# Router work moved between the attention batches of a fused attention and expert kernel

### What does this kernel compute?

```python
h = _layernorm(x) * (1 + ca) + sa
q, k, v = h @ Wq + bq, h @ Wk + bk, h @ Wv + bv
scores = where(causal, q @ k.T / sqrt(128), -1e30)
e = exp(scores - max(scores))          # one maximum for a batch
x = x + ga * (e / sum(e)) @ v          # one sum for a batch
h = _layernorm(x) * (1 + cb) + sb
topv, topi = top_k(h @ gate_w + gate_b, 2)
probs = softmax(topv)
# an expert: y = silu(((h @ w1 + b1) * (h @ w2 + b2)) @ wg + bg) @ w3 + b3
x = x + gb * sum(probs[k] * y[topi[k]] for k in range(2))
```

### What was edited?

In the third and fourth batch the router products of the batch two before it, and the turning back of its normed rows, are put behind the first quarter of the scores; before, they stood between later steps. The turning of normed rows for the router follows the value products directly. On VectorE the router's logits, top two and membership come ahead of the batch's score maximum, and probabilities and positions follow (in the fourth batch ahead of the maximum as well). The first two ranks leave the value products: one stands between the two projections of the third batch, the other behind the scores of the fourth. The top two and their indices lie in PSUM in place of SBUF. The first norm of the fourth batch goes from GpSimd to ScalarE, and ScalarE's order is written out. The first tile's up product comes ahead of the second tile's turn and the last ranks. Smaller parts are left out here: the bank in which each product lies, and the waits that guard the reuse of banks.

```diff
@@ -65,6 +65,8 @@
         scores_ps = psum[:, 4:7, :].rearrange("p a n -> p (a n)")
         tiny = 320
         rs2 = psum[:, 3, T - 2 * NB:T].rearrange("p (a n) -> p a n", a=2)
+        topv = psum[:, 7, 0:J * E].rearrange("p (j e) -> p j e", e=E)
+        topf = psum[:, 7, J * E:J * E + J * K2].rearrange("p (j k) -> p j k", k=K2)
 
         ident = sb("ident", [P, P])
         ident_bf = sb("ident_bf", [P, P], BF16)
@@ -548,7 +549,6 @@
             weights_lo(0)
             refine1(2, B, 3)
             normalise1(2)
-            normalise1(3)
             for b in range(2):
                 row_to(b)
             for n in range(1, 2 * NCH):
...
+            def normalise1(b):
+                act.wait_ge(norm1_step, 7)
+                act.wait_ge(xt_ps_ready, b - 1)
+                for j in range(J):
+                    n = b * J + j
+                    ins = ac(xn[:, b % 2, j], x[:, b, j], ACT.Identity, bias=nmr[:, 0, n:n + 1],
+                             scale=rstd[:, 0, n:n + 1])
+                ins.then_inc(xn3_ready, 1)
+
...
-            for b in range(B + 1):
-                if b == 2:
-                    weights_hi(7)
-                if b >= 2:
-                    h2t_take(b - 2)
-                if b >= 1:
-                    guess2(b - 1)
-                if b == 1:
-                    weights_hi(4)
-                if b + 1 < B:
-                    qk_round(b + 1, 0)
-                    qk_round(b + 1, 1)
-                if b < B:
-                    exps(b)
-                if b == 0:
-                    weights_hi(2)
-                if b + 2 < B:
-                    ht_take(b + 2)
-                if b == 0:
-                    weights_hi(3)
-                if b == 1:
-                    weights_hi(5)
-                if b >= 2:
-                    h2_take(b - 2)
-                    gap_exp(b - 2)
-                if b >= 1:
-                    normalise2(b - 1)
-                if b == 1:
-                    weights_hi(6)
-            h2t_take(B - 1)
+            qk_rounds(1)
+            exps(0)
+            weights_hi(2)
+            ht_take(2)
+            weights_hi(3)
+            normalise1(3)
+            guess2(0)
+            weights_hi(4)
+            qk_rounds(2)
+            exps(1)
+            weights_hi(5)
+            normalise2(0)
+            ht_take(3)
+            h2t_take(0)
+            weights_hi(6)
+            guess2(1)
+            h2_take(0)
+            weights_hi(7)
+            gap_exp(0)
+            qk_rounds(3)
+            exps(2)
+            normalise2(1)
+            h2t_take(1)
+            guess2(2)
+            h2_take(1)
+            gap_exp(1)
+            exps(3)
+            normalise2(2)
+            h2t_take(2)
+            guess2(3)
+            h2_take(2)
+            gap_exp(2)
+            normalise2(3)
+            h2t_take(3)
             xt_round(0)
-            h2_take(B - 1)
+            h2_take(3)
             xt_round(1)
-            gap_exp(B - 1)
+            gap_exp(3)
@@ -847,31 +863,31 @@
             def logits_begin(b):
                 dve.wait_ge(logits_ps_ready, b + 1)
                 blocks = slice(b * J, b * J + J)
-                vec.tensor_tensor(logits[:, blocks], psum[:, gate_in(b), 0:J * E].rearrange("p (j e) -> p j e", e=E),
+                vec.tensor_tensor(logits[:, blocks], psum[:, turned2_in(b), 0:J * E].rearrange("p (j e) -> p j e", e=E),
                                   gate_b[:].unsqueeze(1).to_broadcast([P, J, E]), ALU.add).then_inc(logits_ready, 1)
                 dve.wait_ge(logits_ready, b + 1)
-                for n in range(b * J, b * J + J):
-                    ins = vec.max(topv[:, n], logits[:, n])
+                for j in range(J):
+                    ins = vec.max(topv[:, j], logits[:, b * J + j])
                 done(ins)
-                vec.tensor_tensor(gap[:, blocks], topv[:, blocks, 1], topv[:, blocks, 0], ALU.subtract) \
-                    .then_inc(gap_ready, 1)
-                for n in range(b * J, b * J + J):
-                    ins = vec.max_index(topi[:, n], topv[:, n], logits[:, n])
+                done(vec.tensor_copy(gap[:, blocks], topv[:, :, 0]))
+                vec.tensor_tensor(gap[:, blocks], topv[:, :, 1], gap[:, blocks], ALU.subtract).then_inc(gap_ready, 1)
+                for j in range(J):
+                    ins = vec.max_index(topi[:, b * J + j], topv[:, j], logits[:, b * J + j])
                 ins.then_inc(topi_ready, 1)
 
             def logits_end(b):
                 blocks = slice(b * J, b * J + J)
                 dve.wait_ge(topi_ready, b + 1)
-                done(vec.tensor_copy(topf[:, blocks], topi[:, blocks, 0:K2]))
+                done(vec.tensor_copy(topf[:], topi[:, blocks, 0:K2]))
                 if b == 0:
                     dve.wait_ge(iota_ready, 1)
                 done(vec.tensor_tensor(chosen[:, blocks],
                                        iota_f[:, 0:E].unsqueeze(1).unsqueeze(1).to_broadcast([P, J, K2, E]),
-                                       topf[:, blocks].unsqueeze(3).to_broadcast([P, J, K2, E]), ALU.is_equal))
-                vec.tensor_tensor(member[:, b, 1:J + 1], chosen[:, blocks, 0], chosen[:, blocks, 1], ALU.add) \
-                    .then_inc(member_ready, 1)
-                dve.wait_ge(member_ready, 2 * b + 1)
+                                       topf[:].unsqueeze(3).to_broadcast([P, J, K2, E]), ALU.is_equal))
                 with nc.allow_low_precision("counts of at most 136 are whole numbers that bf16 holds"):
+                    vec.tensor_reduce(member[:, b, 1:J + 1], chosen[:, blocks].rearrange("p j k e -> p j e k"),
+                                      AX_X, ALU.add).then_inc(member_ready, 1)
+                    dve.wait_ge(member_ready, 2 * b + 1)
                     vec.tensor_reduce(member[:, b + 1, 0], member[:, b, 0:J + 1].rearrange("p n e -> p e n"),
                                       AX_X, ALU.add).then_inc(member_ready, 1)
 
@@ -986,62 +1002,60 @@
                 dve.wait_ge(x_loaded[b], 16)
             variances(0, range(2 * J, NB), var1_ready)
             dve.wait_ge(small_loaded, 64)
-            for b in range(B + 2):
-                if b < B:
-                    dve.wait_ge(scores_ready, b + 1)
-                    vec.reduce_max(mx[:], scores_ps[:, 0:SCORES], AX_X).then_inc(mx_ready, 1)
-                if 1 <= b < B:
+            for b in range(B):
+                if b >= 2:
+                    logits_begin(b - 2)
+                    logits_end(b - 2)
+                if b == 3:
+                    probs(1)
+                    positions(1)
+                dve.wait_ge(scores_ready, b + 1)
+                vec.reduce_max(mx[:], scores_ps[:, 0:SCORES], AX_X).then_inc(mx_ready, 1)
+                if b == 2:
+                    probs(0)
+                    positions(0)
+                if b >= 1:
                     refine2_begin(b - 1)
-                if b < B:
-
-                    dve.wait_ge(mx_t_ready, b + 1)
-                    vec.reduce_max(gmx[:], psum[0:1, 6, tiny:tiny + P], AX_X).then_inc(gmx_ready, 1)
-                if 1 <= b < B:
+                dve.wait_ge(mx_t_ready, b + 1)
+                vec.reduce_max(gmx[:], psum[0:1, 6, tiny:tiny + P], AX_X).then_inc(gmx_ready, 1)
+                if b >= 1:
                     refine2_end(b - 1)
-                if b < B:
-                    dve.wait_ge(gmx_bc_ready, b + 1)
-                    vec.tensor_scalar(nbias[:], psum[:, 6, tiny:tiny + 1], -SCALE, None, ALU.mult) \
-                        .then_inc(nbias_ready, 1)
+                dve.wait_ge(gmx_bc_ready, b + 1)
+                vec.tensor_scalar(nbias[:], psum[:, 6, tiny:tiny + 1], -SCALE, None, ALU.mult) \
+                    .then_inc(nbias_ready, 1)
                 if b == 0:
                     v_take(0)
-                if b < 2:
+                if b + 1 < B:
                     v_take(b + 1)
-                if b >= 2:
-                    logits_begin(b - 2)
-                if b == B:
-                    refine2_begin(B - 1)
-                    refine2_end(B - 1)
-                if b >= 2:
-                    logits_end(b - 2)
-                if b == 2:
-                    v_take(B - 1)
-                if b == B + 1:
-                    expert.load(0)
-                    xt_rest(0)
-                    xt_rest(1)
-                if b < B:
-                    dve.wait_ge(total_ready, b + 1)
-                    vec.reciprocal(rinv[:], psum[:, 6, tiny:tiny + 1]).then_inc(rinv_ready, 1)
-                if b >= 2:
-                    probs(b - 2)
-                    positions(b - 2)
-                if b == B - 1:
+                if b == 3:
                     first_tiles_begin()
-                if b == B:
                     first_tiles_end()
-                if b < B:
-
-                    dve.wait_ge(rinv_ready, b + 1)
-                    dve.wait_ge(pv_ready, b + 1)
```

(124 more changed lines are left out.)

### What did one profiled run look like?

The page is one execution under the profiler, slowest core; times in us unless marked ns, Lnnn a source line. Parts: engine busy times, 40 slices in busy tenths (PEclk is TensorE's granted clock), DMA queues, the critical chain, the costliest instruction groups (busy, mean ns, idle before and its releaser), DMA issues.

```text
span 187.6 us, 4486 instructions
## 1 busy us (share of the span) xinstructions
PE 157.8 (84%) x1027; PEld 130.1 (69%) x1027; DVE 133.9 (71%) x470; ACT 120.0 (64%) x308; POOL 111.3 (59%) x161
## 2 busy tenths in 40 slices
PE   3989999997778366899999999999999999999300
PEld 1535666766567253688799999999999999998100
DVE  1878555578785846788767778888887887774584
ACT  6165849885281616167778878888888888887300
POOL 7167999992777787776435554555444444444800
PEclk9999999999988555579999999999999999999955
DMA  4995956995111125433231221112211651040065
GB/s 144 222 309 171 271 167 197 337 386 186 46 57 59 43 71 115 103 114 101 56 88 56 56 45 54 54 57 59 56 50 46 172 176 30 28 142 16 7 176 159
DMA packets 30383, 21.96 MB, mean 117 GB/s; under 512 B 3194, under 2 KB 29189, under 8 KB 30358
## 3 DMA queue, kind: packets, MB, share of 16 engines
q1 hardware_dynamic: 26502, 16.65, 31.1%
q0 software_dynamic: 2272, 4.24, 6.9%
q10 hardware_dynamic: 1584, 0.79, 1.4%
HBM read 15.78 MB, written 6.34 MB: 118 GB/s over the span
## 4 chain that ended last, share of the span: by engine, by line
PE 61%; DVE 10%; SPq 9%; DMA 8%; issue 6%; ACT 3%; POOL 2%; POOLq 0%; DVEq 0%
PE psum L1350 8%; PE psum L1192 5%; PE psum L1220 5%; PE psum L1381 4%; PE psum L1383 4%; PE psum L1382 4%; PE psum L1127 4%; PE psum L1128 4%; PE psum L1129 4%; PE psum L1371 4%; PE psum L1362 4%; PE psum L1161 3%; SPq L417 2%; SPq L421 2%; DMA wmod<-in_L_wmod_dram 2%
## 5 line engine op out<-in xcount | busy, mean ns | idle before, releaser
L561 POOL DMA_INDIRECT y_rows<-y,xg x39 | 45.3, 1162 | 46.1 <-ACT y L733 45.1
L544 POOL DMA_INDIRECT xs_rows<-rows,pos_i x32 | 31.1, 972 | 12.8 <-issue 9.2
L944 DVE TENSOR_TENSOR h2t<-psum,rec 128x512 f32<-128x512 f32 x39 | 27.0, 692 | 15.0 <-PE psum L1129 14.9
L1381 PE MATMUL psum<-rec,zt_hi 128*128 x78 | 25.8, 331 | 0.1
L1350 PE MATMUL psum<-rec,st 128*128 x156 | 23.7, 275 | 0.6 <-ACT st L741 0.6
L487 POOL TENSOR_TENSOR rec<-raw,rec 128x256 fp32r<-128x256 f32 x32 | 22.2, 734 | 1.0 <-ACT rec L635 1.0
L1383 PE MATMUL psum<-rec,zt_hi 128*128 x78 | 22.2, 284 | 0.0
L1382 PE MATMUL psum<-rec,zt_lo 128*128 x78 | 22.2, 284 | 0.0
L745 ACT ACTIVATE ht<-psum 128x256 f32<-128x256 f32 x39 | 15.0, 384 | 10.0 <-PE psum L1383 9.6
L1350 PEld LDWEIGHTS psum<-rec,st 128*128 128x128 f32 x156 | 20.6, 191 | 0.8 <-issue 0.8
L1127 PE MATMUL psum<-rec,xt 128*128 x39 | 19.8, 507 | 1.4 <-DVE h2t L944 1.4
(11 more groups left out here) (191 smaller groups left out, 362.1 us busy)
## 6 DMA issues: line engine op xcount, KB each, us to landing
xg<-xs_rows SPq DMA_DIRECT2D x39, 65.0 KB, 1.9
raw<-in_L_ffn_w_dram SPq DMA_DIRECT2D x8, 256.0 KB, 4.4
raw<-in_L_ffn_wg_dram SPq DMA_DIRECT2D x4, 512.0 KB
rec<-in_L_ffn_b_dram SPq DMA_DIRECT2D x2, 1024.0 KB, 6.9
raw<-y_rows SPq DMA_DIRECT2D x3, 512.0 KB, 4.3
x<-in_L_attn_x_dram SPq DMA_DIRECT2D x4, 256.0 KB, 4.3
rec<-in_L_ffn_w_dram SPq DMA_DIRECT2D x2, 512.0 KB, 6.5
rec<-in_L_ffn_bg_dram SPq DMA_DIRECT2D x1, 1024.0 KB, 10.1
```

Source lines behind the costliest of these rows:

```text
L544: nc.gpsimd.indirect_dma_start(xs_rows, bass.IndirectOffsetOnAxis(pos_i[:, n:n + 1].bitcast(U32), axis=0), rows[:, b % 2, j, k], None).the ...
L561: nc.gpsimd.indirect_dma_start(y_rows, bass.IndirectOffsetOnAxis(xg[:, t % XR, AT_TO:AT_TO + 1].bitcast(U32), axis=0), y[:, t % YR], None, ...
L944: vec.tensor_tensor(x12[:], psum[:, UP], b12, ALU.add).then_inc(m_x12, 1)
L1381: mm(acc, hi, w_hi, start=False, stop=False, skip_group_check=True)
```

### How long did it take before?

| what | before |
|---|---|
| median of 3 runs | 189.81 us (188.76 to 190.13) |
| the profiled execution: its time, its span | 189.34 us, 187.6 us |
| TensorE busy, share of the span | 157.8 us, 84% |
| VectorE busy | 133.9 us, 71% |
| ScalarE busy | 120.0 us, 64% |
| GpSimd busy | 111.3 us, 59% |

### Did it help?

Change in run time: +1.8%.

| what | before | after |
|---|---|---|
| median | 189.97 us (188.76 to 190.32, 4 runs) | 192.99 us (191.62 to 194.29, 4 runs) |
| the profiled execution: its time, its span | 189.34 us, 187.6 us | 193.11 us, 191.4 us |
| residual of the second batch starts | 34.52 us | 34.53 us |
| residual of the third batch starts | 46.36 us | 48.34 us |
| residual of the fourth batch starts | 58.89 us | 63.47 us |

The changed kernel takes 1.0176 times as long, 95% interval 1.0135 to 1.0217: it is 3.0 us slower. The last four rows of the table are start times in the two traces (the residual is VectorE's addition of the attention to x). They place the loss. Up to the second batch nothing moved. The third batch costs 1.97 us more (13.81 for 11.84 from residual to residual), the fourth 2.60 more (15.13 for 12.53), and the way from there to the first tile 0.89 less (12.33 for 13.22).

What follows compares the result with a forecast made beforehand. VectorE's chain through an attention batch was taken to set the time. Plus 1.8, plus 0.8, plus 1.0 and minus 1.2 made plus 2.4 us, taken as 2.2 for possible hiding: 192.0 us, range 188.6 to 194.3.

Steps and rivals of the forecast that it cites:

- three stages of its sum: Fourth batch plus 1.8 us, third batch plus 0.8, stretch behind the attention plus 1.0 and minus 1.2; together plus 2.4.
- The fourth batch's maximum, said to start 3.3 us later: Fourth batch on VectorE: 3.80 us of router work ahead of the maximum, less a little hidden by the old 0.46 wait.
- The 1.5 us that were to come back in the fourth batch: Fourth batch: about 1.5 us regained as first ranks and turned rows leave the value products, making the batch plus 1.8.
- The third batch, said to lose 0.8: Third batch: router work costs about 2.2 us, the faster subtraction of the top two gives 1.4 back: plus 0.8.
- the gain of 1.4 us from the subtraction of the top two: Third batch on VectorE: the subtraction, 1.60 us before, was estimated at 0.17, giving 1.4 us back.
- The stretch behind the attention, said to change by plus 1.0 and minus 1.2: Plus 1.0 us: third batch's router delays the last refinement; minus 1.2: no 0.89 transfer wait, first up product before second turn.
- The strongest way to the other side: TensorE, fed more evenly, keeps full clock; 10 us at 0.51 at the tiles' start shrink by about half: near 187.5 us.

### Why was the prediction right, and which of its terms were off?

The forecast was slower, 192.0 us within 188.6 to 194.3; the kernel took 192.99 us for 189.97 before. The direction and the main mechanism held: router work that VectorE now does ahead of the score maximum makes the maximum late. All three stages of its sum were mis-sized, and they partly cancelled.

**The main cause.** The changed kernel is 3.0 us slower because the new places of the router's steps lengthen the chain from one batch's residual to the next batch's exponentials, and because TensorE, which waits longer in that chain, runs the products behind its waits at the low clock. From the start of the residual to the start of the exponentials' bias it is 8.31 us for 5.88 in the third batch and 8.28 for 5.76 in the fourth. With the other parts of the change kept and the router's steps back in their old places the kernel took 188.15 us, so the new places cost 4.8 us and the other parts bring 1.6. Two things lengthen the chain. TensorE has gate products and turning back in front of three quarters of the scores, and VectorE has the router block in front of the maximum. With VectorE's order alone put back, 190.25 us were measured: that gives back 2.7 us and leaves 2.1 with TensorE's order. The split depends on what is put back first. With TensorE's products alone moved behind the scores, all five executions were slower still (195.10 to 198.21 us), as VectorE's router work then waits for them ahead of the maximum.

The clock's part was measured by filling TensorE's waits with products that nobody reads, with the new places and with the old ones. By the stages of the traces, 3.3 of the 5.8 us lost in the third and fourth batch are then left as the longer chain and 2.4 were the low clock. By the whole times 2.2 of 4.8 us are left. So the clock is about half of the cost; a sharper figure is not shown.

**The fourth batch's maximum, said to start 3.3 us later.** It did: 3.62 us behind the variances for 0.46 before, 3.16 later. VectorE's router work, put at 3.80 us, did hold it, but it was not the only thing that would have. With that work moved behind the bias again, only 1.28 came back, because the maximum then waited 2.33 us for scores that end 1.9 later. The prediction had no term for the products inside the scores.

**The 1.5 us that were to come back in the fourth batch,** because ranks and turned rows leave the value products, came to 0.56: from maximum to residual 9.44 us for 10.00 before. That gain lies ahead of the bias. Behind it, where the ranks and turned rows left, nothing was won: 6.85 us from bias to residual for 6.77. The twenty value products took 4.62 us at the low clock, where before their three pieces took 4.09; with TensorE's waits filled they took 2.48, and the way from bias to residual 4.51. So the fourth batch lost 2.60, not 1.8.

**The third batch, said to lose 0.8, lost 1.97.** This is the term that was most off. Its cost came as said: 2.2 us were forecast for the router's work ahead of the maximum, and the maximum started 2.23 later behind the residual (4.75 us for 2.52). What failed is the gain of 1.4 us from the subtraction of the top two. The subtraction itself, 1.60 us before, took 0.16, with a copy of 0.16 in front, and in the kernel that keeps the old places the batch got 1.17 shorter. But in the changed kernel the way from maximum to residual shrank by 0.26 alone (9.06 for 9.32), because the low clock came a batch earlier than before, behind a wait of TensorE of 1.34 us. The value projection took 1.89 us for 1.16 and the value products 3.26 for 2.48; with the waits filled both were back, and the batch got 0.99 shorter. The sum had no term for this clock.

Why the subtraction took 1.60 us: in the kernel before it ended at 42.70 us, and GpSimd's last subtraction of weights at 42.68. The Trainium skill's page "SBUF — State Buffer", section "Who interferes with whom", calls the port pair that VectorE and GpSimd share an exclusive lock, and says that a VectorE instruction with two inputs in SBUF contends with a GpSimd instruction that reads SBUF. By that rule an operand in PSUM takes the stall away, and the trace agrees: 0.16 us at 37.65, while GpSimd worked on weights from 36.69 to 42.20.

**The stretch behind the attention, said to change by plus 1.0 and minus 1.2,** came to minus 0.89. The last refinement reached its scale 4.36 us behind the residual, for 3.59 before, so plus 0.77, and the gains came to 1.66. The wait of 0.89 us for the first transfer went, and the first up product came ahead of the second turn.

**The sum** of the three stages is plus 3.7 us in the traces, where the forecast had plus 2.4 and took 2.2. Both losses in the attention were put too small and the gain behind it too small as well, and the medians moved by 3.0 us, less than the traced executions. That the forecast lay within 1.0 us of the median is in part luck.

**The strongest way to the other side,** a clock that stays up because TensorE is fed more evenly, ran the other way: 0.88 for 1.00 in 34 to 46 us, and the stretch of half clock at the start of the tiles moved and did not shrink. The traces and the changed kernel with its waits filled show why. TensorE was not fed more evenly, it waited longer: 1.34 us and 2.28 us for VectorE's maxima in the third and fourth batch, and 1.70 us for 1.11 ahead of the fourth batch's value products. The Trainium skill's page "TensorE: Matmul & The Clock Gate", section "What's actually happening", says that the clock is set by how busy the engine has lately been. The kernel with its waits filled agrees: products that nobody reads brought the two batches to 1.00 and 3.67 us back.

### What carries over to other kernels?

An engine's list makes everything ahead of a step a condition of that step, and of what that work itself waits for. Before work is moved to an earlier place, look whether the engine was waiting there on the critical path, and how long: here VectorE had 0.46 us of idle time, and the work was 3.80 us long and had to wait for products of its own. A wait of TensorE can have a second price in the products that follow it, so compare the same products' durations before and after a change. A change of several parts can hold a gain and a loss: here the parts that left the order alone were worth 1.6 us.

### What was not expected?

A single wait of 1.34 us in the third batch was followed by the low clock: the value projection took 1.89 us for 1.16 and the value products 3.26 for 2.48. With eight products in that wait both kept their times. The length of a wait does not tell alone: the kernel before waited 1.06 us in the third batch (until 44.96) and kept 1.00, and 1.11 us in the fourth (until 53.78) and fell to 0.50. What made the difference was not tried.

The stalled subtraction took 1.60 us though a GpSimd subtraction lasts 0.72: it ended only with the last of a row of them. In the changed kernel a product of probabilities with both inputs in SBUF took 0.43 us at 41.11, for 0.17 at other places, and ended at 41.54, inside such a row. Why one could go in between and the other not was not tried.

Filling TensorE's waits with products that nobody reads made the slower kernel as fast as the kernel before (0.9984). In the kernel with the old places it brought 0.88 us in the fourth batch, which the wait for the row transfers took back.
